# Norms outside the attention loop: eps added by ScalarE's root, a norm of a norm from the variance alone, and the token root by ScalarE

**Profile.** One profiled execution on the slowest core, in us unless ns is written; L12 is line 12 of the kernel. 1 busy time (PEld: TensorE's weight loads), 2 busy tenths in 40 slices (PEclk: granted clock), 3 DMA queues, 4 the chain that ended last, 5 costly groups with the idle time before them and its releaser, 6 DMA issues.

```text
span 611.7 us, 11828 instructions; the slowest of 8 cores (610.7 to 611.7 us)
## 1 busy us (share of the span) xinstructions
PE 573.8 (94%) x4543; PEld 179.3 (29%) x4543; DVE 412.0 (67%) x892; ACT 515.1 (84%) x601; POOL 41.7 (7%) x58
## 2 busy tenths in 40 slices
PE   1899999999999999999999999999999999999995
PEld 1331223222222122222212222222222244447463
DVE  5880266884747889845469884735889966668734
ACT  3779999999999999999999999999999964424243
POOL 5540100000100000001000000200000010010000
PEclk9999999999999999999999999999999999999999
DMA  8326335321112111111121111111111000000000
GB/s 236 120 80 149 100 116 174 89 74 55 62 45 74 61 60 57 57 53 58 52 64 54 55 61 57 60 54 53 57 62 58 14 1 2 1 1 2 0 4 11
DMA packets 29204, 37.31 MB, mean 61 GB/s; under 512 B 5494, under 2 KB 19062, under 8 KB 29014
## 3 DMA queue, kind: packets, MB, share of 16 engines
q1 hardware_dynamic: 28854, 36.23, 19.8%
q10 hardware_dynamic: 288, 0.26, 0.2%
HBM read 33.00 MB, written 3.47 MB: 60 GB/s over the span
## 4 chain that ended last, share of the span: by engine, by line
PE 54%; ACT 26%; issue 10%; DVE 8%; DMA 1%; POOL 1%; DVEq 0%
ACT ring L1357 24%; PE banks L788 22%; PE banks L763 12%; PE banks L825 2%; PE banks L629 2%; PE banks L650 1%; PE banks L853 1%; PE banks L950 1%; PE banks L957 1%; PE banks L951 1%; DMA ident<-in_ident 1%; DVE stats L1534 1%; PE banks L963 1%; PE banks L1068 1%; PE banks L838 1%
## 5 line engine op out<-in xcount | busy, mean ns | idle before, releaser
L1357 ACT ACTIVATE ring<-banks 128x1024 f32<-128x1024 f32 x488 | 452.1, 1096 | 11.4 <-PE banks L763 10.6
L788 PE MATMUL banks<-ring,VAUG 128*32 128x512 f32 x1952 | 260.0, 604 | 0.2 <-issue 0.2
L763 PE MATMUL banks<-head_q,head_k 64*128 64x512 bf16 x688 | 113.0, 383 | 8.5 <-ACT ring L1357 5.6
L763 PEld LDWEIGHTS banks<-head_q,head_k 64*128 64x128 bf16 x688 | 27.1, 93 | 124.2 <-ACT ring L1357 98.4
L788 PEld LDWEIGHTS banks<-ring,VAUG 128*32 128x32 f32 x1952 | 38.5, 108 | 81.8 <-issue 68.5
L763 PE MATMUL banks<-head_k 64*128 64x512 bf16 x336 | 57.0, 383 | 3.7 <-ACT ring L1357 2.2
L1895 DVE COPY acc_sb<-banks 128x512 f32<-128x512 f32 x24 | 16.6, 691 | 39.9 <-PE banks L788 39.8
L1508 POOL TENSOR_TENSOR rstd<-spread,minus_half 128x4 f32<-128x4 f32 (+1 forms) x13 | 13.0, 1003 | 420.5 <-DVE spread L1564 310.2
L1376 ACT ACTIVATE ring<-banks 128x640 f32<-128x640 f32 x32 | 20.8, 701 | 20.7 <-PE banks L951 20.7
L1722 DVE TENSOR_REDUCE group_max<-banks 128x1 f32<-128x512 f32 x36 | 24.9, 692 | 16.1 <-PE banks L853 14.9
L763 PEld LDWEIGHTS banks<-head_k 64*128 64x128 bf16 x336 | 13.8, 93 | 59.4 <-ACT ring L1357 48.4
(11 more groups left out here) (325 smaller groups left out, 634.6 us busy)
## 6 DMA issues: line engine op xcount, KB each, us to landing
head_k<-k_parts SPq DMA_DIRECT2D x124, 96.0 KB
head_q<-q_parts SPq DMA_DIRECT2D x84, 48.0 KB
head_k<-k_parts SPq DMA_DIRECT2D x124, 32.0 KB
head_k<-q_parts SPq DMA_DIRECT2D x42, 48.0 KB
eT<-in_table SPq DMA_DIRECT2D x1, 1536.0 KB, 11.1
eT<-in_ew SPq DMA_DIRECT2D x4, 384.0 KB, 4.5
head_q<-q_low SPq DMA_DIRECT2D x84, 16.0 KB
X<-in_x SPq DMA_DIRECT2D x4, 256.0 KB, 6.3
```

The lines of the kernel that those rows point to most:

```text
L763: last = T_.matmul(banks[:, 2 * (m % 3) + y, :], safe_k[b][rows_of, first:first + P], safe_q[b][rows_of, :], start=True, stop=True)
L788: last = T_.matmul(banks[32 * j:32 * (j + 1), 6 + r % 2, part], VAUG[:, tile, h // RUN, first:first + 32], held[j // 2][:, BANK * (j % 2) ...
L1357: A.activation(ring[:, u % RING, 2 * BANK * x_:2 * BANK * (x_ + 1)].rearrange("p (a n) -> p a n", a=2), banks[:, 2 * (m % 3):2 * (m % 3) + ...
```

**Timings so far.**

| what | value |
|---|---|
| median of 3 runs | 613.59 us |
| profiled execution: its own time, its span | 613.47 us, 611.7 us |
| span of the cores | 610.7 to 611.7 us |
| TensorE / VectorE / ScalarE / GpSimd busy | 573.8 / 412.0 / 515.1 / 41.7 us |
| chain that ended last: TensorE, ScalarE, issue, VectorE | 54, 26, 10, 8% |
| roots on ScalarE (L1298) | 10, of 203 ns |
| powers on GpSimd (L1508) | 13 of 1003 ns in the loop, 1 of 849 ns behind it |

**Computes.**

```python
def _layernorm(x, axis=-1, eps=1e-05):
    m = jnp.mean(x, axis=axis, keepdims=True)
    v = jnp.var(x, axis=axis, keepdims=True)
    return (x - m) / jnp.sqrt(v + eps)

x = x + _layernorm(_L0_attn_ref(_layernorm(x), ...))   # 16 heads of 8 over all 2048 tokens, its own norm at the end
x = x + _layernorm(_L0_ffn_ref(_layernorm(x), ...))    # rmsnorm, latent attention, rmsnorm (eps 1e-6), 8 experts, top 2
x = x + _layernorm(_L1_attn_ref(_layernorm(x), ...))   # attention in a window of 64
x = x + _layernorm(_L1_ffn_ref(_layernorm(x), ...))    # begins with a layernorm of its own (eps 1e-5), 128 -> 512 -> 128
```

**Change tried.** Biases for ScalarE's root (1e-5, its square, 1e-6) are written by GpSimd at the start. ScalarE reads the variance itself and adds the eps as the root's bias, in the four groups at the start and in the norms behind the loop. The last block's second norm is taken from the variance v of the sum as 1 / sqrt(v (1 + eps) + eps^2) and applied to the sum directly; the first norm's reciprocal follows it. The root behind the latent attention goes from GpSimd to ScalarE, with a load of the Sqrt table before it and one of Exp behind it. The fillers go from 17 to 14, from 31 to 29 and from 29 to 15. In `finish_group` and `own_tokens` only a helper's name changes. Context lines are cut to those next to a change.

```diff
@@ -221,7 +221,8 @@
         minus_half = sb("minus_half", [P, C])
-        idle = sb("idle", [P, 1])
+        idle = sb("idle", [P, 2])
+        eps = sb("eps", [P, 3])
         shift = sb("shift", [P, C])
@@ -334,6 +335,7 @@
         s_v, s_p = sem("dve_step"), sem("pool_step")
+        s_eps = sem("eps_ready")
         s_var, s_dev, s_norm = sem("variance_ready"), sem("deviation_ready"), sem("chunk_normalised")
@@ -1045,7 +1047,7 @@
-                keep_warm(17, banks[:, 0, :])
+                keep_warm(14, banks[:, 0, :])
                 own_transposes(A_at["x2"], lambda t: XNo[:, t, :], T, s_tok2)
@@ -1076,7 +1078,7 @@
-                keep_warm(31, fill_a(A_at["xw"]))
+                keep_warm(29, fill_a(A_at["xw"]))
                 own_transposes(A_at["xw"], lambda t: XNo[:, t, :], T, s_xw)
@@ -1148,7 +1150,7 @@
-                    keep_warm(29, banks[:, 1, :])
+                    keep_warm(15, banks[:, 1, :])
                     own_transposes(A_at["h"], lambda t: XNo[:, 1 + t, :], QT, s_h)
@@ -1295,11 +1297,15 @@
                 act.wait_ge(s_var, roots[0])
-                A.activation(dev[:, a:b], spread[:, a:b], ACT.Sqrt).then_inc(s_dev, 1)
-
-            def preload(func):
-
-                A.activation(idle[:, :], ident[:, 0:1], func)
+                A.activation(dev[:, a:b], mv[:, a:b, 1], ACT.Sqrt, bias=eps[:, 0:1]).then_inc(s_dev, 1)
+
+            def deviation_of_normed(a, b, to):
+
+                A.activation(dev[:, to:to + b - a], mv[:, a:b, 1], ACT.Sqrt, scale=1.0 + NORM_EPS, bias=eps[:, 1:2]).then_inc(s_dev, 1)
+
+            def preload(func, n=0):
+
+                A.activation(idle[:, n:n + 1], ident[:, 0:1], func)
@@ -1321,6 +1327,7 @@
+            act.wait_ge(s_eps, 1)
             deviation(0, 4)
@@ -1375,6 +1382,11 @@
+            preload(ACT.Sqrt, 1)
+            roots[0] += 1
+            act.wait_ge(s_var, roots[0])
+            A.activation(dev[:, 0:T], again[:, 0:T], ACT.Sqrt, bias=eps[:, 2:3]).then_inc(s_dev, 1)
+            preload(ACT.Exp)
             take(A_at["x2"], XTo[:, :], bank_a(A_at["x2"])[:, 0:NT], ACT.Identity, scale=cols[:, 1:2])
@@ -1426,8 +1438,10 @@
             deviation(1, T)
-            for _ in range(2):
-                deviation(GC + 1, GC + T)
+            roots[0] += 1
+            act.wait_ge(s_var, roots[0])
+            deviation_of_normed(GC + 1, GC + T, 2 * GC)
+            A.activation(dev[:, GC + 1:GC + T], mv[:, GC + 1:GC + T, 1], ACT.Sqrt, bias=eps[:, 0:1]).then_inc(s_dev, 1)
             preload(ACT.Silu)
@@ -1447,6 +1461,9 @@
+            for n, value in enumerate((NORM_EPS, NORM_EPS ** 2, RMS_EPS)):
+                last = G.memset(eps[:, n:n + 1], value)
+            last.then_inc(s_eps, 1)
             link(G.memset(VAUG[:, :, :, :], 0.0))
@@ -1512,7 +1529,6 @@
                     inverse_root(rstd, GC * g, GC * (g + 1))
-            inverse_root(again, 0, T)
@@ -1529,34 +1545,33 @@
-            def statistics_of(src, tiles):
+            def statistics_of(src, tiles, at=0, for_act=False):
                 for c in tiles:
-                    last = v.bn_stats(out=stats[:, c, :], in_=src(c))
+                    last = v.bn_stats(out=stats[:, at + c, :], in_=src(c))
                 link(last)
                 for c in tiles:
-                    last = v.bn_aggr(out=mv[:, c, :], in_=stats[:, c, :])
-                link(last)
+                    last = v.bn_aggr(out=mv[:, at + c, :], in_=stats[:, at + c, :])
+                if for_act:
+                    last.then_inc(s_var, 1)
+                else:
+                    link(last)
-            def inverse_root(to, var, eps, a, b, alone=False, factor=1.0):
-
-                add = v.tensor_scalar(spread[:, a:b], var, factor, eps, ALU.mult, ALU.add)
-                if alone:
-                    powers[0] += 1
-                    add.then_inc(s_sum2, 1)
-                    dve.wait_ge(s_root, powers[0])
-                    return
+            def inverse_by_pool(to, var, eps, a, b, factor=1.0):
+
+                v.tensor_scalar(spread[:, a:b], var, factor, eps, ALU.mult, ALU.add).then_inc(s_sum2, 1)
+                powers[0] += 1
+                dve.wait_ge(s_root, powers[0])
+
+            def inverse_of(to, a, b, at=None):
+
                 norms[0] += 1
-                add.then_inc(s_var, 1)
                 dve.wait_ge(s_dev, norms[0])
-                link(v.reciprocal(to, dev[:, a:b]))
-
-            def inverse_deviation(tiles, eps, alone=False):
-                a, b = tiles[0], tiles[-1] + 1
-                inverse_root(rstd[:, a:b], mv[:, a:b, 1], eps, a, b, alone)
+                at = a if at is None else at
+                link(v.reciprocal(to[:, a:b], dev[:, at:at + b - a]))
@@ -1566,13 +1581,6 @@
-            def norm_of_normed(tiles, eps):
-
-                a, b = tiles[0], tiles[-1] + 1
-                link(v.tensor_tensor(again[:, a:b], mv[:, a:b, 1], rstd[:, a:b], ALU.mult))
-                link(v.tensor_tensor(again[:, a:b], again[:, a:b], rstd[:, a:b], ALU.mult))
-                inverse_root(again[:, a:b], again[:, a:b], eps, a, b)
-
             def normalise(src, dst, tiles):
@@ -1586,13 +1594,7 @@
             def statistics_of_sum(tiles):
-
-                for c in tiles:
-                    last = v.bn_stats(out=stats[:, GC + c, :], in_=XO[:, c, :])
-                link(last)
-                for c in tiles:
-                    last = v.bn_aggr(out=mv[:, GC + c, :], in_=stats[:, GC + c, :])
-                link(last)
+                statistics_of(lambda c: XO[:, c, :], tiles, GC, True)
@@ -1646,7 +1648,7 @@
-                inverse_root(rstd[:, a:b], mv[:, a:b, 1], NORM_EPS * RMS_EPS, a, b, True, 1.0 + RMS_EPS)
+                inverse_by_pool(rstd[:, a:b], mv[:, a:b, 1], NORM_EPS * RMS_EPS, a, b, 1.0 + RMS_EPS)
                 for c in range(GC):
@@ -1728,8 +1730,7 @@
                 a, b = 4 * g, 4 * g + 4
-                statistics_of(lambda c: X[:, c, :], range(a, b))
-                v.tensor_scalar(spread[:, a:b], mv[:, a:b, 1], 1e-5, None, ALU.add).then_inc(s_var, 1)
+                statistics_of(lambda c: X[:, c, :], range(a, b), 0, True)
                 norms[0] += 1
@@ -1917,7 +1918,7 @@
                 statistics_of(lambda c: XO[:, c, :], own)
-                inverse_deviation(own, 1e-5, True)
+                inverse_by_pool(rstd[:, 0:T], mv[:, 0:T, 1], NORM_EPS, 0, T)
                 link(normalise(lambda c: XO[:, c, :], XF, own))
@@ -2023,8 +2024,8 @@
             link(v.tensor_tensor(again[:, 0:T], mv[:, 0:T, 0], mv[:, 0:T, 0], ALU.mult))
-            link(v.tensor_tensor(again[:, 0:T], mv[:, 0:T, 1], again[:, 0:T], ALU.add))
-            inverse_root(again[:, 0:T], again[:, 0:T], 1e-6, 0, T, True)
+            v.tensor_tensor(again[:, 0:T], mv[:, 0:T, 1], again[:, 0:T], ALU.add).then_inc(s_var, 1)
+            inverse_of(again, 0, T)
             for t in own:
@@ -2086,12 +2087,11 @@
             dve.wait_ge(s_dd, D_at["wqk"])
-            statistics_of(lambda c: XF[:, c, :], own)
-            inverse_deviation(own, 1e-5)
-            behind = range(GC, GC + T)
+            statistics_of(lambda c: XF[:, c, :], own, 0, True)
+            inverse_of(rstd, 0, T)
             add_scaled(lambda c: XF[:, c, :], own)
             statistics_of_sum(own)
-            inverse_deviation(behind, 1e-5)
+            inverse_of(rstd, GC, GC + T)
             for c in own:
@@ -2182,18 +2182,17 @@
             dve.wait_ge(w_proj, QT)
-            statistics_of(projected, own)
-            inverse_deviation(own, 1e-5)
-            behind = range(GC + 1, GC + T)
+            statistics_of(projected, own, 0, True)
+            inverse_of(rstd, 1, T)
             add_scaled(projected, own)
             statistics_of_sum(own)
-            inverse_deviation(behind, 1e-5)
-            norm_of_normed(behind, 1e-5)
+            inverse_of(again, GC + 1, GC + T, 2 * GC)
+            for t in own:
+                v.tensor_scalar(XNo[:, t, :], XO[:, t, :], mv[:, GC + t, 0:1], again[:, GC + t:GC + t + 1], ALU.subtract, ALU.mult).then_inc(s_h, 1)
+            inverse_of(rstd, GC + 1, GC + T)
             for t in own:
             link(last)
-            for t in own:
-                v.tensor_scalar(XNo[:, t, :], XF[:, t, :], again[:, GC + t:GC + t + 1], None, ALU.mult).then_inc(s_h, 1)
```

**After the run.** The kernel needs nearly the same time, 0.42% less.

The changed kernel takes 611.24 us (median of 6 runs, 610.67 to 611.55) beside 614.04 us of the kernel before (6 runs, 613.47 to 614.79). The ratio is 0.9958, 95% interval 0.9947 to 0.9969: faster by 0.42%, or 2.80 us by the medians. The profiled execution took 610.67 us, with a span of 608.9 us on core 6.

A forecast was written before the change was run, and what follows sets the result against it. Outside the untouched attention loop, serial norm chains bound the time, the last stage passing from TensorE's fillers to ScalarE's table load. Gains 0.5 + 0.4 + 2.35 + 0.2 + 0.3 = 3.75 us gave 609.8 us, range 608.9 to 611.3.

The forecast's parts named there:

- the last stage: Last stage: 15 fillers instead of 29 free TensorE earlier; copy yT then bound by ScalarE's table load; gain 2.35 us.
- the start: Kernel start: two eps additions ahead of the first normalise go, 0.2 to 0.4 us; taken as a gain of 0.3.
- The token root: Root behind the latent attention, on ScalarE instead of GpSimd's power: XTo earlier despite reloading the Exp table; gain 0.5 us.
- The eps additions: Norms behind the loop: eps additions of 0.17 us and 0.03 between instructions go; 0.4 before the window stage, 0.2 in the final norm.
- Two norms before the window stage: Norms before the window stage: two eps additions go and the table load shifts with them; gain 0.4 us.
- the final one: Final norm: loses one eps addition; gain 0.2 us.
- The clock: Before the first FC matmuls: TensorE idles about a microsecond, granted clock might halve for the last 15 us, ending near 613.8.

**Why the prediction was right in its direction and too high in its size.**

The forecast was 609.8 us, a gain of 3.8 from 613.59; measured were 611.24 us and a gain of 2.80 from 614.04, just inside the upper end of the forecast range (608.9 to 611.3). Of the 1.44 us between forecast and result 0.99 are gain that did not come, and 0.45 the higher median of the kernel before. The main cause of the gain is the last stage, 2.30 us; the step that failed is the start, forecast as 0.3 us won and measured as 0.34 us lost.

**The last stage: right, and the main cause.** The prediction said that 29 filling matmuls held TensorE past the time at which the second norm was ready, and that with 15 of them the copy yT (the transposed tiles, which the last block's first matmuls wait for) would come by ScalarE's table load, 2.35 us earlier. It came 2.30 us earlier: 4.70 us behind the stage's first statistics and not 7.00, on every core. This one stage is four fifths of the measured gain. It takes both halves of the edit. With 29 fillers put back and all norms left short, yT came at 6.99 and the kernel took 613.13 us (the kernel before, run beside it, 613.93). With only the fillers cut, from 29 to 23, and the norms of before, it came at 6.11 us and the kernel took 612.75. With the second norm taken by the old chain and 20 fillers it came at 5.79 and the kernel took 611.75. So 0.89 us was slack that fillers alone caused, 0.32 us the eps additions (three of them, at 0.11), and 1.09 us the norm of the norm from the variance alone.

**The token root: right.** Forecast 0.5 us by a root on ScalarE instead of a power on GpSimd, with the Exp table's return as the new bound; measured 0.51, and the copy XTo follows the table load's idle activation without a gap. That is read from the traces alone: no run has the root's move without the three fillers fewer ahead of it, so what each does is not shown.

**The eps additions: the mechanism right, the size nearly double.** Each was taken as 0.17 us and 0.03 between two instructions, all gained. But the root that adds the eps takes 0.30 us where it took 0.20, so one norm gains 0.11, not 0.20. Two norms before the window stage gained 0.21 us (forecast 0.4), the final one 0.12 (forecast 0.2). It is not the variance's spaced elements: the token root reads packed values and takes 0.30 too. The Trainium skill, "ScalarE: Activation LUTs", section "What ACT_TABLE_LOAD costs", says that each operand of one value per partition adds about 93 ns to an activation. The trace agrees: median 296 ns with the eps operand, 203 without.

**The start: the step that failed.** The prediction took 0.3 us of gain from two additions ahead of the first normalisation, and had no term for ScalarE's first table load, as if it stayed where it was. Instead ScalarE's first normalisation came 0.34 us later, 9.45 us and not 9.11. The additions did go; but the new wait for the eps constants made ScalarE's first table load, 1.28 us, wait for the first variance at 7.4 us, where it had run at 1.66 us in idle time. With one small root put between the two waits, so that the load is early again, the normalisation came at 8.79 us, and the loop began 0.67 us earlier than in the kernels with the late load; that kernel took 610.19 us beside 611.24, and the mean span of its cores was 0.70 us shorter. The gain was there, 0.32 us, and the late load took 0.66 back. The diff showed that the first root got a second wait; that the load would take the late one of the two, the trace showed.

**The clock: the feared way did not come.** The prediction gave as the strongest way to the other side that TensorE's clock would halve after an idle microsecond. TensorE idled 0.99 us before the last stage's matmuls and the granted clock stayed at 1.00, the level of 2.4 GHz, in the 4.8 us behind.

**Not forecast.** The expert stage is 0.17 us shorter on every core, 19.18 us and not 19.35. It goes at VectorE's last gating product, before which the engine idled 0.63 us before the change and 0.28 after it. On core 1 that product started 0.46 us after both of its inputs were done, and 0.11 after the change, so it was not waiting for them. All four kernels with the changed norms have the shorter stage, and the kernel of before with only fewer fillers in its last stage has not; no run isolates which part of the change does it, and it stays open. And in the profiled executions the slowest core gained less than the median core, 2.8 against 3.15 us: on two cores of the kernel after, the slowest among them, VectorE's end and the span's end are 2.9 us apart and not 2.3. The final store took longer to issue on the slowest (1.51 us for its two transfers where the slowest core before showed 0.84). Over more executions, 6 of the kernel after and 21 of the one before, the slowest core gained 2.66 us on the mean and the median core 2.82, so most of that difference belongs to the one execution.

**What to carry to other kernels.**

Fillers that keep TensorE warm run in its program order, so they are a delay of fixed length: shorten them with the chain that they cover, and before shortening the chain see which of the two ends last. An operand given to ScalarE is not free: 0.09 us here, about half of the 0.20 us that the small VectorE instruction took. When an engine's first activation gets a second wait, look where its table load lands, and give the load an instruction of its own ahead of the wait that comes late.

**What the runs showed of the hardware that was not expected.**

- A table load can carry the wait of the activation behind it. At the start it ran at 1.66 us when the first root had one wait and at 7.38 us when it had two; with a small root that waits for eps alone put ahead, it ran at 1.66 us again.
- A table load cost 1.28 us here and no more: the idle activation behind it starts 0.01 us after its end (596.27 and 1.28, then 597.56), and a load starts 0.02 us behind the activation before it (595.97 and 0.28, then 596.27). The Trainium skill, "ScalarE: Activation LUTs", section "What ACT_TABLE_LOAD costs", gives the same 1283 ns, and with a drain about 2.66 us for a switch; here the measurement decides, 1.31 us from the end of the activation before the load to the start of the one behind it.
- Two activations in a row overlap: the copy behind the token root started 0.09 us before the idle activation ahead of it had ended (547.48, with 547.37 and 0.20). So the wait for a table load is that much shorter than the sum of its rows.
